# A recommendation tower on 8 cores: GpSimd adds the halves of 58 items, sums over rows dealt over four quadrants

### Which function is being tuned?

```python
e = jnp.stack([tbl_f[ids[:, f]] for f in range(40)], axis=1)      # 2048 x 40 x 64
p, q = e[:, rowidx], e[:, colidx]                                  # 780 pairs
z = jnp.einsum('bie,fie,bif->bi', p, param, q)                     # param 64 x 780 x 64
h = jnp.concatenate([z, dense_ctx], axis=1)                        # 796 columns
h = jnp.maximum(h @ W_top1 + b_top1, 0.0)                          # 512
h = jnp.maximum(h @ W_top2 + b_top2, 0.0)                          # 256
y = h @ W_top3                                                     # 1
```

### What was edited?

For 58 of the 90 quads GpSimd adds the second half of E to the first, in place in the product ring, and one matmul sums the item over rows in place of two. 43 of these items are added between gathers, one half item (128x256) at a time, where a spacer stood, and 15 after the last gather, a whole item (128x512) at a time. The sums of a burst are dealt over the four quadrants by their number, and issued one quadrant after the other. The ring of products has 16 items, four of them sharing their memory with the one-hot tiles, and a burst is summed six items after its last product where it was three. Spacers no longer end with a wait for their own completion.

```diff
...
 Item = namedtuple("Item", "kind quads fields")
 HALF = E // 2
 RINGS = 3
-W_ITEMS, PROD_RING, ONEHOTS, STAGES = 32, 12, 8, 7
-BURST, SUM_LAG = 8, 3
+W_ITEMS, PROD_RING, ONEHOTS, STAGES = 32, 16, 8, 7
+ONEHOT_SLOT = 12
+BURST, SUM_LAG = 8, 6
 ROWS_PER_SLOT, SLOTS = 4, 8
 GROUP_ITEMS = 4 * SLOTS
 LAST_QUADRANTS = 3
...
 NI = len(ITEMS)
 
 
-def plan_sums():
-
-
-    places, taken, half_free, g = [], 0, None, 0
-    for item in ITEMS:
-        if g < 3 and item.kind == "single" and half_free:
-            places.append((g, half_free[0], half_free[1] + 2))
-            half_free = None
+def plan_groups():
+
+    ends, taken, half_free = [], 0, False
+    for n, item in enumerate(ITEMS):
+        if len(ends) == FULL_GROUPS:
+            break
+        if item.kind == "single" and half_free:
+            half_free = False
             continue
-        if g < 3 and taken == GROUP_ITEMS:
-            g, taken, half_free = g + 1, 0, None
-        if g == 3:
-            places.append((g, [(n % LAST_QUADRANTS, ROWS_PER_SLOT * (n // LAST_QUADRANTS)) for n in (2 * taken, 2 * taken + 1)]))
-        else:
-            places.append((g, taken % 4, ROWS_PER_SLOT * (taken // 4)))
-            if item.kind == "single":
-                half_free = places[-1][1:]
+        if taken == GROUP_ITEMS:
+            ends, taken, half_free = ends + [n], 0, False
+        half_free = half_free or item.kind == "single"
         taken += 1
-    return places
-
-
-PLACES = plan_sums()
+    return ends + [NI]
+
+
 FULL_GROUPS = 3
 W1_BLOCKS = 2 * FULL_GROUPS + 1
-FIRST_LAST = min(n for n in range(NI) if PLACES[n][0] == FULL_GROUPS)
+GROUP_ENDS = plan_groups()
+FIRST_LAST = GROUP_ENDS[FULL_GROUPS - 1]
 FIRST_ITEM = [min(n for n in range(NI) if max(f // 2 for f in ITEMS[n].fields) >= F) for F in range(COUPLES)]
 CHUNKS = [(0, 2), (2, 4)] + [(a, min(a + 4, NI)) for a in range(4, NI, 4)]
-GROUP_ENDS = [max(n for n in range(NI) if PLACES[n][0] == g) + 1 for g in range(FULL_GROUPS)] + [NI]
 
 
 def plan_bursts():
...
 BURSTS = plan_bursts()
 
 
+def plan_adds():
+
+
+    adds = {}
+    for F in range(2, COUPLES):
+        if F in LOOKED_COUPLES:
+            continue
+        quads = [n for n in range(FIRST_ITEM[F - 2], FIRST_ITEM[F - 1]) if ITEMS[n].kind == "quad"]
+        most = min(len(quads), 2 if F < 12 else 3 if F < 14 else 4)
+        adds[F] = [quads[(2 * i + 1) * len(quads) // (2 * most)] for i in range(most)]
+    quads = [n for n in range(FIRST_ITEM[COUPLES - 2], FIRST_LAST) if ITEMS[n].kind == "quad"]
+    return adds, [n for i, n in enumerate(quads) if i % 5 != 4]
+
+
+ADDS, LATE_ADDS = plan_adds()
+ADDED = sorted(sum(ADDS.values(), []) + LATE_ADDS)
+
+
+def sums_of(n):
+    return 1 if ITEMS[n].kind == "single" or n in ADDED else 2
+
+
+def group_of(n):
+    return sum(n >= end for end in GROUP_ENDS)
+
+
+def plan_sums():
+
+
+    places, used, half_free = {}, [0] * 4, None
+    for a, b in BURSTS:
+        if a in GROUP_ENDS:
+            used, half_free = [0] * 4, None
+        if a >= FIRST_LAST:
+            for n in range(a, b):
+                m = 2 * (n - FIRST_LAST)
+                places[n] = [(x % LAST_QUADRANTS, ROWS_PER_SLOT * (x // LAST_QUADRANTS)) for x in (m, m + 1)]
+            continue
+        load = [0] * 4
+        for n in sorted(range(a, b), key=lambda n: (ITEMS[n].kind, n in ADDED)):
+            single = ITEMS[n].kind == "single"
+            if single and half_free:
+                places[n], half_free = (half_free[0], half_free[1] + 2), None
+            else:
+                v = min((v for v in range(4) if used[v] < SLOTS), key=lambda v: (load[v], used[v], v))
+                places[n] = (v, ROWS_PER_SLOT * used[v])
+                used[v] += 1
+                if single:
+                    half_free = places[n]
+            load[places[n][0]] += sums_of(n)
+    return places
+
+
+PLACES = plan_sums()
+
+
 def burst_of(n):
     return next(x for x, (a, b) in enumerate(BURSTS) if a <= n < b)
+
+
+def plan_order(x):
+
+
+    parts = [[] for _ in range(4)]
+    for n in range(*BURSTS[x]):
+        if ITEMS[n].kind == "last":
+            for t, (v, row) in enumerate(PLACES[n]):
+                parts[v] += [(n, v, h, t, row) for h in range(2)]
+        else:
+            v, row = PLACES[n]
+            parts[v] += [(n, v, h, None, row) for h in range(sums_of(n))]
+    return [part[i] for i in range(max(map(len, parts))) for part in parts if i < len(part)]
 
 
 def build(B, CTX, table_rows, H1, H2):
...
         looked_f16 = sb("looked_f16", [NL, WIDE + P * NL], F16)
         looked_ids = sb("looked_ids_sb", [P, NL, WIDE])
         looked_tables = sb("looked_tables", [P, 2 * NL, SLICES, E])
-        onehot = sb("onehot", [P, ONEHOTS, WIDE])
         stage = sb("stage", [P, STAGES, BLOCKS, 2, E])
         pT = sb("pT", [P, COUPLES, B])
         p4 = sb("p4", [P, QUADS, 2, B])
         q_last = sb("q_last", [E, B])
         w = sb("w", [P, W_ITEMS, WCOLS])
         prod = sb("prod", [P, PROD_RING, 2, 2, B])
+        onehot = prod[:, ONEHOT_SLOT:ONEHOT_SLOT + 4, :, :, :].rearrange("p n h t b -> p (n h t b)").rearrange(
+            "p (n b) -> p n b", b=WIDE)
         zs = sb("zs", [P, FULL_GROUPS, WIDE])
         zs_last = sb("zs_last", [P, B])
         w1 = sb("w1_sb", [P, W1_BLOCKS, H1])
...
 
         @block.gpsimd
         def _(pool):
-            pool.memset(spacer[:, :], 0.0).then_inc(spacer_ready, 1)
+            pool.memset(spacer[:, :, :], 0.0).then_inc(spacer_ready, 1)
             pool.wait_ge(spacer_ready, 1)
             pool.wait_ge(idx_loaded, 16)
-            done = 0
+            done = made = 0
             for n, F in enumerate(GATHERED_COUPLES):
                 if n >= STAGES:
                     pool.wait_ge(turned, n - STAGES + 1)
-                for c in range(BLOCKS):
-                    for x in range(2):
-                        f = 2 * F + x
-                        pool.indirect_dma_start(
-                            out=stage[:, n % STAGES, c, x, :], out_offset=None, in_=tables[f][:, :],
-                            in_offset=bass.IndirectOffsetOnAxis(ap=idx[:, c, ORDER[f]:ORDER[f] + 1], axis=0),
-                        ).then_inc(gathered[n % STAGES], 16)
-                        done += 1
-                        if done > SPACED_FROM:
-                            pool.tensor_tensor(spacer[:, :], spacer[:, :], spacer[:, :], ALU.add).then_inc(spacer_ready, 1)
-                            pool.wait_ge(spacer_ready, 1 + done - SPACED_FROM)
+                halves = [(m, t) for m in ADDS[F] for t in range(2)]
+                for y in range(2 * BLOCKS):
+                    c, x = y // 2, y % 2
+                    f = 2 * F + x
+                    pool.indirect_dma_start(
+                        out=stage[:, n % STAGES, c, x, :], out_offset=None, in_=tables[f][:, :],
+                        in_offset=bass.IndirectOffsetOnAxis(ap=idx[:, c, ORDER[f]:ORDER[f] + 1], axis=0),
+                    ).then_inc(gathered[n % STAGES], 16)
+                    done += 1
+                    now = halves[y * len(halves) // 4:(y + 1) * len(halves) // 4]
+                    for m, t in now:
+                        if t == 0:
+                            pool.wait_ge(prod_ready, m + 1)
+                        both = prod[:, m % PROD_RING, :, t, :]
+                        pool.tensor_tensor(both[:, 0, :], both[:, 0, :], both[:, 1, :], ALU.add).then_inc(added, 1)
+                    if done > SPACED_FROM and not now:
+                        made += 1
+                        if made > 2:
+                            pool.wait_ge(spacer_ready, made - 1)
+                        space = spacer[:, made % 2, :]
+                        pool.tensor_tensor(space, space, space, ALU.add).then_inc(spacer_ready, 1)
+            for m in LATE_ADDS:
+                pool.wait_ge(prod_ready, m + 1)
+                both = prod[:, m % PROD_RING, :, :, :].rearrange("p h t b -> p h (t b)")
+                pool.tensor_tensor(both[:, 0, :], both[:, 0, :], both[:, 1, :], ALU.add).then_inc(added, 2)
 
         @block.scalar
         def _(act):
...
             def products(n):
                 item = ITEMS[n]
                 dve.wait_ge(T_ready, n + 1)
+                if n == ONEHOT_SLOT:
+                    dve.wait_ge(onehot_used, SLICES * NL)
                 if n >= PROD_RING:
                     dve.wait_ge(reduced, burst_of(n - PROD_RING) + 1)
                 sums = T[:, ring(n):ring(n) + 2 * WIDE].rearrange("p (t h b) -> p t h b", t=2, h=2)
...
             def reduce(x):
                 a, b = BURSTS[x]
                 pe.wait_ge(prod_ready, b)
+                if any(n < b for n in ADDED):
+                    pe.wait_ge(added, 2 * sum(n < b for n in ADDED))
                 if x == 0:
                     pe.wait_ge(p4_ready, EARLY_COUPLES)
-                for n in range(a, b):
-                    g, *place = PLACES[n]
-                    values = prod[:, n % PROD_RING, :, :, :]
```

(43 more changed lines are left out.)

### Where does the old version spend its time?

The page is one execution under the profiler, slowest core; times in us unless marked ns, Lnnn a source line. Parts: engine busy times, 40 slices in busy tenths (PEclk is TensorE's granted clock), DMA queues, the critical chain, the costliest instruction groups (busy, mean ns, idle before and its releaser), DMA issues.

```text
span 226.4 us, 4168 instructions; the slowest of 8 cores (224.1 to 226.4 us)
## 1 busy us (share of the span) xinstructions
PE 203.2 (90%) x1470; PEld 125.5 (55%) x1470; DVE 132.8 (59%) x139; ACT 45.0 (20%) x119; POOL 95.7 (42%) x130
## 2 busy tenths in 40 slices
PE   7799991996089999999999999999999999999996
PEld 5476460544063647547473755737474756638683
DVE  1894974329024867909596695929677795914000
ACT  3336280303030330313030303210030300000022
POOL 2777575757666666666575757520000000000000
PEclk9699999599758999999999999999999999999999
DMA  5999543014953241513343241503000000000000
GB/s 104 277 294 334 199 109 110 13 30 141 284 208 110 74 143 20 191 20 104 110 107 110 83 133 35 185 9 116 3 0 3 0 0 0 4 0 3 0 0 0
DMA packets 9102, 20.75 MB, mean 92 GB/s; under 512 B 2301, under 2 KB 2574, under 8 KB 9082
## 3 DMA queue, kind: packets, MB, share of 16 engines
q1 hardware_dynamic: 6570, 18.19, 24.3%
q0 software_dynamic: 2048, 2.10, 5.4%
q10 hardware_dynamic: 464, 0.19, 0.7%
HBM read 20.48 MB, written 0.00 MB: 90 GB/s over the span
## 4 chain that ended last, share of the span: by engine, by line
PE 61%; POOL 15%; issue 11%; DVE 6%; DMA 4%; DVEq 0%; ACT 0%; POOLq 0%; ACTq 0%
PE T L435 31%; PE z L462 20%; POOL stage L290 10%; DVE prod L377 6%; POOL spacer L296 5%; DMA stage<-tbl,idx 3%; PE turn L473 2%; PE T L473 2%; PE T L452 2%; PE turn L415 1%; PE T L512 1%; DMA idx<-ids 1%; PE T L518 0%; PE turn L476 0%; PE T L476 0%
## 5 line engine op out<-in xcount | busy, mean ns | idle before, releaser
L377 DVE TENSOR_TENSOR prod<-T,p 128x1024 f32<-128x1024 f32 x95 | 110.6, 1218 | 64.6 <-PE T L435 59.1
L435 PE MATMUL T<-pT,w 64*128 64x256 f32 x780 | 107.5, 405 | 3.1 <-DVE prod L377 2.7
L435 PEld LDWEIGHTS T<-pT,w 64*128 64x128 f32 x780 | 77.2, 193 | 31.1 <-issue 26.2
L290 POOL DMA_INDIRECT stage<-tbl,idx x64 | 62.7, 979 | 50.8 <-POOL spacer L296 46.9
L462 PE MATMUL z<-prod,consts_sb 128*32 128x512 f32 x380 | 49.7, 604 | 0.0
L296 POOL TENSOR_TENSOR spacer<-spacer 128x200 f32<-128x200 f32 x61 | 32.6, 534 | 1.3
L462 PEld LDWEIGHTS z<-prod,consts_sb 128*32 128x32 f32 x380 | 14.4, 111 | 29.1 <-issue 29.1
L319 ACT COPY pT<-turn 128x256 f32<-128x256 f32 x17 | 6.3, 372 | 119.2 <-PE turn L415 107.4
L325 ACT COPY p<-turn 32x256 f32<-32x256 f32 x68 | 24.7, 363 | 0.8
L415 PE MATMUL turn<-consts_sb,stage 128*128 128x128 f32 x28 | 6.6, 319 | 13.9 <-DMA stage<-tbl,idx 13.9
L360 DVE TENSOR_SCALAR onehot<-looked_ids_sb,row_of_sb 128x512 f32<-128x512 f32 x32 | 16.1, 575 | 3.0 <-ACT looked_ids_sb L311 3.0
(11 more groups left out here) (37 smaller groups left out, 47.1 us busy)
## 6 DMA issues: line engine op xcount, KB each, us to landing
w<-param SPq DMA_DIRECT2D x25, 512.0 KB, 3.6
looked_tables<-tbl SPq DMA_DIRECT2D x8, 224.0 KB
w_sb<-w SPq DMA_DIRECT2D x7, 256.0 KB, 6.9
stage<-tbl,idx POOLq DMA_INDIRECT x64, 2.9
w<-param SPq DMA_DIRECT2D x2, 256.0 KB, 6.1
w_sb<-w SPq DMA_DIRECT2D x1, 512.0 KB, 8.3
looked_tables<-tbl SPq DMA_DIRECT2D x8, 26.0 KB
w<-param SPq DMA_DIRECT2D x1, 128.0 KB, 3.1
```

The costliest lines, as they stand in the source:

```text
L290: pool.indirect_dma_start(out=stage[:, n % STAGES, c, x, :], out_offset=None, in_=tables[f][:, :], in_offset=bass.IndirectOffsetOnAxis(ap= ...
L377: dve.tensor_tensor(to, sums, ps, ALU.mult).then_inc(prod_ready, 1)
L435: mm = pe.matmul(T[:, ring(n) + WIDE * t + B * h:ring(n) + WIDE * t + B * (h + 1)], w[rows, n % W_ITEMS, P * h:P * (h + 1)], values, start ...
```

### How long did it take before?

| | before |
|---|---|
| time, median of 3 runs | 228.04 us (228.01 to 228.37) |
| profiled execution | 227.98 us, span of its slowest core 226.4 us |
| spans of the 8 cores | 224.1 to 226.4 us, granted clock 0.955 to 0.977 |
| TensorE matmul busy | 203.2 us (90%) |
| TensorE busy in 20:40, 40:60, 60:80 us | 13.69, 14.29, 16.44 us of 20 |
| TensorE busy in the 20 us windows from 80 to 200 us | 19.44 to 19.88 us each, granted clock 1.00 |
| granted clock in 40:60 and 60:80 us | 0.84 and 0.77 |
| sums over rows into `z` (L462) | 380 instructions, two to a matmul, 49.7 us busy; 60 of them, 7.96 us, lie before 80 us, the other 41.8 us after |
| VectorE products of a quad (L377) | 95 of 1218 ns, 110.6 us; VectorE busy 132.8 us (59%) |
| GpSimd gathers (L290) and spacers (L296) | 64, median 957 ns, and 61 of 534 ns; the last gather starts at 147.2 us |
| gather, issue to landing | median 2.9 us, 2.4 to 6.9 us |
| chain that ended last | PE 61%, POOL 15%, issue 11%, DVE 6%, DMA 4% |

### What did the forecast say?

The prediction took gathers to set the pace before 80 us and TensorE's weight products and sums after. From 228.0 us it took 12.5 for sums and 2 for early couples, added 0.5 for late GpSimd, and gave 213 us, range 208 to 219.5.

### What happened to the run time?

Change in run time: +7.0%.

| | before | after |
|---|---|---|
| time, median | 228.02 us (227.95 to 228.37) | 244.31 us (242.96 to 245.01) |
| ratio to before, 95% interval | | 1.070, 1.065 to 1.076 |
| profiled execution, span of its slowest core | 227.98, 226.4 us | 244.98, 243.2 us |
| granted clock of the cores | 0.955 to 0.977 | 0.900 to 0.915 |
| turn of couple 11 starts | 80.1 us | 108.8 us |

A forecast was written before the change was run, and what follows sets the result against it.

The forecast's parts named there:

- The step that failed: Early couples, up to 80 us: they gain on the shorter gather cycle but now wait for products; 2 us gained.
- The sums on the path: Ten bursts after 80 us: 160 sums fall to 111, 29 us in place of 41.8 us, giving 12.5 us.
- A burst costs its fullest quadrant: Bursts of sums on TensorE: each lasts as long as its fullest quadrant, about 0.9 us per round of four.
- Half an item: GpSimd's addition of half an item, 256 elements: an estimated 0.7 us.
- a couple with four added items: GpSimd's gathers and additions for one couple: about 10.5 us, just under TensorE's 11 to 12 us for its items.
- the 1.14 us that the forecast read from one row: GpSimd's gather cycle as the forecast read it from the profile before: 1.14 us.
- Its premise that the gathers set the pace: Before 80 us: gathers set the pace, as the turn at 63.12 us had waited 8.34 us for one.
- The case named for a slower end: Half-item addition taking 1.6 us beside VectorE: last gather near 205 us, end about 257 us; slower had chance 0.04.
- The faster cycle of gathers: GpSimd's gathers up to 80 us: with the spacer's wait gone, 0.3 us to the next start; 2 us gained.

### Why was the prediction wrong?

The prediction was 213 us, range 208 to 219.5 us, faster with a chance of 0.95; measured were 244.3 us, 7% slower than before.

**The main cause.** 13 of the additions stand between the gathers of couples 5 to 11 (a couple is two fields, four gathers) and wait for products that TensorE can feed only once the couple gathered last has been transposed (its turn). GpSimd works through its instructions in order, so the gathers behind such an addition wait too, and the next product needs them. By the Trainium skill, "PSUM — Partial Sum Buffer", section "Engine vs sequencer instructions", the queues of ScalarE, VectorE and GpSimd are strictly first in, first out; the trace agrees, as GpSimd issued no gather in the 16.17 us that it stood before the addition of item 2. Each such couple then takes a round of turn, weight product, product of VectorE, addition, up to three gathers and a landing, 11.4 us for couples 7 and 8, where the gathers before ran on at four times 2.28, 9.1 us. Without these 13 additions the kernel takes 205.5 us, 0.901 of before (0.897 to 0.906); with their waits put back and still none of the 13 additions, 242.5 us in the one run made. The waits alone, with what follows from them, cost 37 us.

**The step that failed** was "The early couples gain on this cycle but now wait for products; I count 2 us gained to 80 us". The wait was seen and no price was put on it. Measured, the turn of couple 11 came 28.7 us later (108.8 against 80.1 us), and without the waits it would have come 11.4 us sooner than before (68.7 us). Two things were not asked: when the first product exists (item 2 at 28.6 us, while the gather behind its addition would have begun near 13 us), and what its successors hang on. An estimate of the loop could be added up from the profile before and the forecast's own 0.7 us for an addition: 1.05 for the item, 1.22 for its product, 0.7 for the addition, 4.0 for two more gathers with their additions and 2.9 for the last landing, 9.9 us without the turn, more than the 9.1 us that the gathers had taken. It gives the direction; the rounds measured, 11.4 to 18.5 us, are longer by the turn (0.66 us), by the lower clock, by bursts of sums inside two of them and by one late landing.

**What TensorE's clock did.** In the gaps it fell: 0.67 to 0.82 granted in the windows from 20 to 100 us, so for parts of them 1.2 GHz, where the run without the waits had 0.91 to 1.00. The first item after a wait took 2.03 us against 1.09 us, and the first two bursts, of three rounds and of four, took 4.37 and 5.54 us against 2.77 and 3.62 us at full clock: 3.5 us in these two. Added up over the items, turns and bursts of the chain up to the turn of couple 11, the lower clock took some 11 us with the whole change and some 3 us in the run without the waits. By this estimate about 8 of the 37 us are the clock's and the rest is waiting; no run separates the two.

**What held.** The sums on the path: 12.5 us were forecast, and from the turn of couple 11 to the end the span shrank from 146.3 to 134.5 us, 11.8 us. Of these some 8 us are the additions' own: with no addition at all the stretch took 142.0 us, with the 45 from couple 12 on 134.0 us. A burst costs its fullest quadrant, 0.9 us a round: three rounds 2.7 us, four 3.6 us. Half an item was put at 0.7 us and took 0.73 us; a couple with four added items at 10.5 us, and its four gathers from 125.97 us on took 10.5 us (the next couple's began at 136.46 us). The Trainium skill, "GPSIMD Engine Reference", section "Elementwise — side-by-side cycle accounting", has about 2.6 cycles for each element of a two-input operation; between 256 and 512 elements this trace has (1274 - 734) / 256 = 2.11 ns, 2.5 cycles at the page's 1.2 GHz, and it agrees.

**The forecast's arithmetic.** 228.0 - 12.5 - 2 + 0.5 is 214.0 us and not 213, and 41.8 - 29 us is 12.8 us and not 12.5. The 10.5 us for a couple comes out with 0.96 us for a gather, the median; with the 1.14 us that the forecast read from one row it would be 11.4 us. None of this decides the outcome. Its premise that the gathers set the pace, for which it had a wait of 8.34 us of TensorE, holds in part for another reason: the gather waited for landed 7.4 us after its start, where the median is 2.9 us, so some 4.5 us of the wait are one late landing.

**The case named for a slower end** was a slow addition, 1.6 us for half an item. The addition was as quick as forecast. Slower came by order, not by speed.

**A gain that was sized too small.** The faster cycle of gathers, worth some 2 us in the forecast, is worth more than the sums when nothing else holds the gathers: in the kernel of before, leaving out GpSimd's wait for its own spacer (the small addition between two gathers) alone gives 211.7 us, 16 us less. The whole change hid that under the new waits.

### What carries over to other kernels?

Before giving idle time of an engine to new work, ask what that engine's queue feeds: an instruction that waits holds all behind it, and if these feed what it waits for, the time of the whole loop, not the engine's busy time, sets the pace. Put such work behind the issues that the awaited stage needs, or start it where the producers are well ahead (here, from couple 12 on: 205.5 us in place of 244.3 us). And where a change has several parts, time the plainest one alone: two spacer tiles in place of one brought 16 us by themselves.

### What did the runs show of the hardware?

- A wait of GpSimd for its own last addition costs more than it seems: 0.77 us from the end of a spacer to the next gather with the wait, 0.16 us without, so 0.6 us at each of 60 gathers.
- Gathers 1.7 us apart in place of 2.28 us did not slow the kernel: with the spacer's wait alone removed, no core's TensorE waited longer than 0.2 us for a gather. With the even dealing, the larger ring and the later bursts on top, and no addition, the same cadence left waits of up to 5.0 us on seven of the eight cores, all for couple 10.
- A gather landed late now and then: the last one of couple 9 landed 7.4 us after its start before and 7.9 us with the change; the last one of couple 10 landed 7.4 us after its start in the run without the early additions and 7.8 us in the run without any. The median is 2.8 to 2.9 us. What delays these was not tried.
